# GpSimd's order in the attention half: roots one group ahead, normalization directly behind the low parts of p

### Which function is being tuned?

```python
def attn(x, W, b):
    qkv = jnp.einsum('bsd,fd->bsf', x, W) + b
    q, k, v = jnp.split(qkv, 3, axis=-1)
    attn = jnp.einsum('bik,bjk->bij', q, k) / k.shape[-1]
    attn = jax.nn.softmax(attn, axis=1)
    return jnp.einsum('bij,bjk->bik', attn, v)

def ternary_linear(x, w):            # w_t: sign(w) where |w| > mean|w| / 2, else 0
    x_norm = x / (rms(x) + 1e-8)
    return jnp.einsum('bsd,fd->bsf', x_norm, w_t)

def ffn(x, w_up, w_down):
    h = jax.nn.gelu(ternary_linear(x, w_up), approximate=False)
    return ternary_linear(h, w_down)

x = x + attn(layernorm(x), W, b)
x = x + ffn(layernorm(x), w_up, w_down)
```

### What was edited?

In rounds 1 to 4 the roots of group s + 2 stood between `p_rest` and `apply_norm` of group s + 2. Now the roots of group s + 3 stand behind `apply_norm` of group s + 2 in every round, and the roots of group 3 stand ahead of the rounds. On GpSimd the order from one round to the next is now `p_rest(s - 1)`, `apply_norm(s + 2)`, `roots(s + 3)`, `p_rest(s)`. No operation is added or taken away, and the other engines' programs are as they were.

```diff
             apply_norm(2)
             compare_below(1)
+            roots(3)
             for s in range(A_END):
                 if s >= 1:
                     if s >= 2:
                         for j in range(P_SPLIT):
                             p_rest(s - 1, j)
-                    if s + 2 < A_END:
-                        roots(s + 2)
                     if pool_tiles(s + 2):
                         apply_norm(s + 2)
-                    if s + 3 >= A_END:
-                        roots(s + 3)
+                    roots(s + 3)
             apply_norm(A_END + 2)
```

### What did one profiled run look like?

The page is one execution under the profiler, slowest core; times in us unless marked ns, Lnnn a source line. Parts: engine busy times, 40 slices in busy tenths (PEclk is TensorE's granted clock), DMA queues, the critical chain, the costliest instruction groups (busy, mean ns, idle before and its releaser), DMA issues.

```text
span 130.9 us, 3391 instructions
## 1 busy us (share of the span) xinstructions
PE 117.5 (90%) x1209; PEld 87.4 (67%) x1209; DVE 114.9 (88%) x413; ACT 87.5 (67%) x187; POOL 87.9 (67%) x149
## 2 busy tenths in 40 slices
PE   4987989999999999999998959999989899999660
PEld 1253546949587694956848735979786879779660
DVE  2898989799799998999989969799999999998842
ACT  3183394949869595985947899549767685969000
POOL 2449887198788979798896597664969698130330
PEclk9999999999999999999999999999999999999997
DMA  4892000000000000000000000002020202102022
GB/s 132 259 381 92 0 0 5 0 0 0 5 3 3 0 5 0 0 3 0 5 0 0 0 0 5 0 5 80 3 85 0 80 3 85 66 14 88 0 80 80
DMA packets 2896, 5.12 MB, mean 39 GB/s; under 512 B 448, under 2 KB 576, under 8 KB 2880
## 3 DMA queue, kind: packets, MB, share of 16 engines
q1 hardware_dynamic: 2736, 4.92, 10.5%
q10 hardware_dynamic: 144, 0.00, 0.1%
HBM read 2.82 MB, written 2.10 MB: 38 GB/s over the span
## 4 chain that ended last, share of the span: by engine, by line
DVE 39%; ACT 19%; issue 14%; PE 13%; POOL 10%; DMA 2%; DVEq 0%; POOLq 0%
ACT prob L318 10%; DVE psQ L530 7%; DVE xT_lo L506 5%; DVE bn L475 5%; DVE h_lo L572 4%; POOL rms L430 4%; ACT p_hi L324 4%; DVE x L599 3%; PE psO L810 3%; POOL xn L409 3%; DMA x<-in_x 2%; DVE mv L488 2%; DVE v_lo L550 2%; DVE on_diag L583 2%; DVE v_s L543 2%
## 5 line engine op out<-in xcount | busy, mean ns | idle before, releaser
L409 POOL TENSOR_SCALAR xn<-x,nmean,rstd 128x128 f32<-128x128 f32 x56 | 25.3, 464 | 8.7 <-DVE rstd L565 6.8
L318 ACT ACTIVATE prob<-psS,nbias,scl 128x512 f32<-128x512 f32 x32 | 24.5, 775 | 5.1 <-DVE nbias L535 4.9
L415 POOL TENSOR_TENSOR p_lo<-prob,p_hi 128x512 f16<-128x512 f32 x18 | 20.3, 1157 | 5.3 <-ACT p_hi L324 5.3
L572 DVE SCALAR_TENSOR_TENSOR h_lo<-h_hi,psS 128x512 f16<-128x512 f16 x32 | 20.7, 678 | 1.9 <-ACT h_hi L340 1.8
L530 DVE TENSOR_REDUCE psQ<-psS 128x1 f32<-128x512 f32 x32 | 20.7, 689 | 0.6 <-PE psS L780 0.6
L333 ACT ACTIVATE psS<-psS 128x512 f32<-128x512 f32 x32 | 17.7, 598 | 1.2 <-PE psS L825 1.2
L340 ACT ACTIVATE h_hi<-psS 128x512 f16<-128x512 f32 x32 | 17.7, 624 | 0.0
L430 POOL TENSOR_TENSOR rms<-meansq,p_half 128x4 f32<-128x4 f32 x8 | 8.1, 1006 | 12.5 <-DVE on_diag L583 12.5
L838 PE MATMUL psQ<-h_hi 128*128 128x128 f16 x128 | 15.2, 219 | 1.0 <-DVE h_lo L572 1.0
L475 DVE BATCH_NORM_STATS2 bn<-x 128x6 f32<-128x128 f32 x64 | 13.7, 277 | 1.9 <-DMA x<-in_x 1.9
L839 PE MATMUL psQ<-h_lo,h_hi 128*128 128x128 f16 x128 | 15.2, 219 | 0.0
(11 more groups left out here) (121 smaller groups left out, 329.1 us busy)
## 6 DMA issues: line engine op xcount, KB each, us to landing
x<-in_x SPq DMA_DIRECT2D x8, 256.0 KB, 5.7
out<-x SPq DMA_DIRECT2D x8, 256.0 KB, 2.0
ffn_w<-in_w_up_t SPq DMA_DIRECT2D x1, 256.0 KB, 4.7
ffn_w<-in_w_down_t SPq DMA_DIRECT2D x1, 256.0 KB, 5.2
w_nat<-in_w SPq DMA_DIRECT2D x1, 192.0 KB, 2.9
b_col<-in_b_cols ACTq DMA_DIRECT2D x1, 1.5 KB, 3.0
```

Of the source, the lines that this page charges most:

```text
L318: nc.scalar.activation(prob[:, s % 2, j, :], psS[j][:, :], ACT.Exp, bias=nbias[:, j:j + 1], scale=scl[:, EXP_SCALE:EXP_SCALE + 1], accum_o ...
L409: last = nc.gpsimd.tensor_scalar(xn[:, u, t * D:(t + 1) * D], x[:, n % GROUPS, t * D:(t + 1) * D], nmean[:, u, t:t + 1], rstd[:, u, t:t + ...
L415: nc.gpsimd.tensor_tensor(p_lo[:, s % 2, j, :], prob[:, s % 2, j, :], p_hi[:, s % 2, j, :], ALU.subtract).then_inc(plo_pool, 1)
L572: nc.vector.scalar_tensor_tensor(out=h_lo[:, s % 2, c, :], in0=h_hi[:, s % 2, c, :], scalar=-1.0 / S_H, in1=psS[c][:, :], op0=ALU.mult, op ...
```

### How long did it take before?

| | |
|---|---|
| time, median of 3 (lowest to highest) | 132.81 us (132.76 to 132.82) |
| the profiled execution: time, span | 132.7 us, 130.9 us |
| PE busy | 117.5 us (90%) |
| DVE busy | 114.9 us (88%) |
| ACT busy | 87.5 us (67%) |
| POOL busy | 87.9 us (67%) |
| POOL xn, 56 instructions | 25.3 us |
| POOL p_lo, 18 instructions | 20.3 us |
| granted TensorE clock | 0.994 |

### Did it help?

New time over old: 1.0209, so slower.

The kernel with the change takes 135.40 us (median of 5 runs), before it took 132.82 us beside it: ratio 1.0209, 95% interval 1.0175 to 1.0242. (The ratios in this document are taken over the single runs, so they differ a little from the quotient of two medians.) It is 2.6 us slower. The forecast was 133.1 us.

What follows compares the result with a forecast made beforehand. First-half rounds were taken as bound by a ScalarE and VectorE loop, TensorE nearly full. About 0.5 us later weighting less 0.23 us for xn left about 0.3 us in three rounds, overlapping to 0.2 to 0.5 us: 133.1 us, range 132.8 to 133.5.

Steps and rivals of the forecast that it cites:

- The direction and the start of the reasoning: GpSimd, first half: roots wait for mv ahead of p_lo, ending it at 45.8 instead of 44.8; slower by over 0.2%: chance 0.45.
- The prediction's 1.9 us: GpSimd: without the roots between p_lo and xn, xn starts about 1.9 us sooner; TensorE can regain only 0.23 us.
- the path by which the prediction had it slower: TensorE's weighting waits for late p_lo; about 0.3 us remain and reach kq_hi and then exp, where ScalarE has no slack.
- the price of the late p_lo: TensorE begins weighting the values about 0.5 us later in groups 1 to 3; overlapping delays cost 0.2 to 0.5 us in all.
- TensorE's delay: Weighting of the values, begun at 45.31 before, starts about 0.5 us later because it waits for all three p_lo.
- The prediction's other side: TensorE slack absorbs late p_lo; 0.23 us of xn waiting saved in two rounds, about 132.4 us; faster by over 0.2%: chance 0.12.
- Size and count: Delay expected in three rounds (groups 1 to 3), where mv comes last on VectorE, not from group 4; 0.2 to 0.5 us in all.

### Why was the prediction wrong?

**The main cause.** In three rounds the instruction of VectorE that makes v_lo, the low part of the values, with both of its inputs in SBUF, stood still for about 0.9 us because GpSimd was still at p_lo, the low part of the exponentials: 1.46 us for the instruction in place of 0.55. v_lo lies between the maxima and the bias that exp waits for, so each standstill lengthened its round by 0.8 to 0.9 us, and the three add up to the 2.6 us. With the first operand of v_lo taken from PSUM (and v_lo's product left out), and the changed order kept, the kernel took 132.84 us in place of 135.40; with the same edit in the old order it took 132.83.

**The direction and the start of the reasoning held.** The prediction said that GpSimd's roots for the norm of a later group, now ahead of p_lo, have to wait for VectorE's mean and variance (mv) of the next group, and that p_lo of a round ends about 1 us later for it. That is what the trace shows: GpSimd waits 1.71 us for mv, then takes the roots, then starts p_lo, 0.96 us later than before by the distance from the first exp of the round before. The prediction's 1.9 us by which the normalization (xn) starts sooner left this delay of p_lo out; by the same reckoning xn starts about 1.1 us sooner in round 4 (8.06 us behind exp in place of 9.16). That the kernel became slower, as forecast, is luck: the path by which the prediction had it slower cost nothing that can be seen, and another one made the loss.

**The step that failed** is the price of the late p_lo. The prediction charged it to TensorE alone, as a wait in front of the weighting of the values, about 0.5 us a round, and expected 0.2 to 0.5 us in all because delays of this kind overlap. It had no term for VectorE being held up by GpSimd at all, and gave no reason for leaving it out. There is no semaphore between p_lo and v_lo, yet the one held up the other, and the three standstills did not overlap: the rounds grew by 0.76, 0.93 and 0.91 us. The hint was in the trace of before: in the rounds that the change touches, v_lo (0.55 us) started within about 0.1 us of the end of p_lo, and GpSimd's first instruction behind p_lo, the small nmean (128x4), took 0.41 us there against 0.19 us elsewhere, with v_lo running beside it. With v_lo's operand in PSUM and the old order it took 0.19 us in these rounds too. So v_lo already held up GpSimd before the change, and a p_lo that ends 1 us later reaches over v_lo.

**TensorE's delay exists and costs nothing that can be seen.** With v_lo's operand in PSUM the weighting of the values in round 4 began at 45.90, right behind the end of p_lo at 45.79. In the old order with the same edit it began at 45.57, in a trace whose times all lie 0.22 us later (the first bias of round 2 starts at 29.81 against 29.59), so it began 0.55 us later for the late p_lo, close to the 0.5 forecast. The first exp of round 5 then came 0.2 us late and that of round 6 by 0.05 us, by the same reckoning, and the kernel took 132.84 against 132.83 us. With TensorE's wait for p_lo removed from the changed kernel instead (p_hi in place of p_lo), the time stayed at 135.44 us.

**The prediction's other side**, a gain of 0.4 us from the earlier xn, found no support: with v_lo's operand in PSUM, the changed order and the old order took the same time to 0.01 us, so the earlier xn and the later p_lo together neither gain nor lose.

**Size and count.** The old order with only one of the three late p_lo, in round 4, gave one long v_lo (1.54 us) and 133.84 us, 1.03 us over before. Round 5 is not among the three, as the prediction had it: mv comes earlier there, and v_lo is back at 0.55 us.

The Trainium skill states the mechanism in "SBUF — State Buffer", section "Who interferes with whom": "A DVE instruction with two SBUF inputs contends with a GpSimd instruction that reads SBUF", and the one that comes second waits until the first ends. This case's trace agrees: 1.46 us for v_lo with two SBUF inputs beside p_lo, 0.55 us with one input moved to PSUM. By it, the sum should have had a term for each instruction of VectorE that has two SBUF inputs and falls into the time of p_lo; by the operands in this kernel that is v_lo alone.

### What carries over to other kernels?

When GpSimd's work is shifted in time, look not only at who waits for its results but at which VectorE instructions with two SBUF operands now fall into it: here one such instruction on the critical chain cost 0.9 us a round without any semaphore between the two. In the trace this showed as an instruction that had grown longer, not as idle time of VectorE with a releaser, so compare the minimum and maximum duration of one tile's instructions between two traces. A test that told the causes apart here was to move one operand to PSUM with the order and the waits kept, beside the same edit in the old order.

### What was not expected of the hardware?

- The standstill works both ways. GpSimd's xn right behind p_lo took 2.05 us for four tiles in the changed kernel, where v_lo was waiting, and 1.75 us with v_lo's operand in PSUM.
- v_lo, which started just after the third of three back-to-back p_lo (1.16 us each) had begun (39.27 and 39.16), ended 0.42 us after that one. Whether it could have got in between two of them is open: in every run with a long v_lo it came after the third had begun.
- VectorE's instructions with one SBUF operand and one PSUM operand kept their length beside p_lo: xT_lo 0.69 us, and v_lo itself 0.55 us once it read PSUM.
